# A context block on one core: exponentials kept in PSUM, one more slot for x, and the context added by ScalarE and GpSimd

## The edit

- `exps` is gone: the exponentials are written over the logits in PSUM, and VectorE's products read them there. TensorE may now write a logits buffer only when `chunk_pool` has read it (it waited for the exponential before).
- `products` has one buffer in place of two, and `chunk_pool` waits for the one before it.
- `xs` has 13 slots in place of 12.
- All second halves of the context are added by GpSimd, all first halves by ScalarE: four chunks (`LEAD`) ahead of the next sample's first exponential, the rest after the exponentials.
- The first group of sample 0 and of the last sample is stored in two pieces. The last group of each sample, and group 0, are loaded in two pieces; the other groups of sample 0, in two pieces before, in one.
- The maximum over chunks (`top`) is taken before the last two `chunk_pool`, and ScalarE's `chunk_weights` comes right after the sample's own exponentials.
- TensorE does `map_pooled` of the sample before ahead of chunk 0 (it came after chunk 0), and `w2` is transposed after chunk 5 of sample 0 (it was after chunk 0).
- The hardware loops are unrolled: no `Fori`, all addresses and counts are constants.

```diff
-    SLOTS = 12
-    EXP_BUFS = 2
+    SLOTS = 13
+    LEAD = 4
+    W2_AT = 5
...
-        exps = sb("exps", [P, EXP_BUFS, CHUNK])
-        products = sb("products", [P, EXP_BUFS, HALVES, CHUNK])
+        products = sb("products", [P, HALVES, CHUNK])
...
+    def load_in_pieces(j):
+        return j < PER or j % GROUPS == GROUPS - 1
+
+    def store_in_pieces(j):
+        return j == 0 or j == LAST * GROUPS
...
+            for j in range(SLOTS):
+                if j == SLOTS - 1:
+                    sp.wait_ge(w2_transposed, HALVES * HALVES)
+                load(j)
+            for j in range(TOTAL):
+                store(j)
+                if j > 0 and j - 1 + SLOTS < TOTAL:
+                    sp.wait_ge(slot_stored[(j - 1) % SLOTS], stores_signalled(j - 1))
+                    load(j - 1 + SLOTS)
...
         @block.gpsimd
+            for n in range(SAMPLES):
+                pool.wait_ge(context_ready, n + 1)
+                for k in range(CHUNKS):
+                    nc.gpsimd.tensor_scalar(resident(n, k, 1), resident(n, k, 1), context[:, n % ROUND, 1:2], None,
+                                            ALU.add).then_inc(second_half_added, 1)
...
         @block.tensor
-                wait(pe, exp_ready, CHUNKS * n + k + 1 - LOGIT_BUFS)
+                if c >= LOGIT_BUFS:
+                    pe.wait_ge(chunk_pooled, c + 1 - LOGIT_BUFS)
...
+            for n in range(SAMPLES):
+                if n > 0:
+                    map_pooled(n - 1)
+                for k in range(CHUNKS):
+                    chunk_logits(n, k)
+                    if n == 0 and k == W2_AT:
+                        transpose_w2()
...
         @block.scalar
-                wait(act, chunk_pooled, c + 1 - EXP_BUFS)
-                nc.scalar.activation(exps[:, k % EXP_BUFS, :], logits[:, (r * CHUNKS + k) % LOGIT_BUFS, :], ACT.Exp,
+                nc.scalar.activation(logits[:, c % LOGIT_BUFS, :], logits[:, c % LOGIT_BUFS, :], ACT.Exp,
...
+            for n in range(SAMPLES):
+                if n > 0:
+                    for k in range(LEAD):
+                        add_context(n - 1, k)
                 for k in range(CHUNKS):
+                    chunk_exp(n, k)
+                    if n > 0 and k + LEAD < CHUNKS:
+                        add_context(n - 1, k + LEAD)
+                chunk_weights(n)
             for k in range(CHUNKS):
-                add_context(LAST, LAST % ROUND, k, halves=HALVES - 1)
+                add_context(LAST, k)
...
         @block.vector
+                if c > 0:
+                    dve.wait_ge(chunk_pooled, c)
+                dve.wait_ge(exp_ready, c + 1)
                 for h in range(HALVES):
-                    last = nc.vector.scalar_tensor_tensor(out=products[:, k % EXP_BUFS, h, :],
-                                                          in0=resident(r, k, h), scalar=1.0,
-                                                          in1=exps[:, k % EXP_BUFS, :], op0=ALU.mult, op1=ALU.mult,
-                                                          accum_out=pools[:, r, h, k:k + 1])
+                    last = nc.vector.scalar_tensor_tensor(out=products[:, h, :], in0=resident(n, k, h), scalar=1.0,
+                                                          in1=logits[:, c % LOGIT_BUFS, :], op0=ALU.mult,
+                                                          op1=ALU.mult, accum_out=pools[:, n % ROUND, h, k:k + 1])
```

More of the change, by code:

```diff
@@ L15, in context_block_kernel @@
     HALVES = C // P
+    BANK = 512
     CHUNK = 1024
@@ L20, in context_block_kernel, with turn, second_pieces, stores_signalled @@
     GROUPS = H * W // GROUP
-    SLOTS = 12
-    BANK = 512
+    TOTAL = SAMPLES * GROUPS
+    SLOTS = 13
     LOGIT_BUFS = 3
-    EXP_BUFS = 2
     ROUND = 3
+    LEAD = 4
     WARM_UPS = 12
     DONE = 16
-    LAG = 1
-    TOTAL = SAMPLES * GROUPS
     LAST = SAMPLES - 1
-    assert (ROUND * GROUPS) % SLOTS == 0 and (ROUND * CHUNKS) % LOGIT_BUFS == 0
-    assert CHUNKS % EXP_BUFS == 0 and LAST % ROUND == 0
+    W2_AT = 5
     x_v = x.rearrange("n (h p) a b -> p n h (a b)", p=P)
     out_v = out.rearrange("n (h p) a b -> p n h (a b)", p=P)
+    def load_in_pieces(j):
+        return j < PER or j % GROUPS == GROUPS - 1
+    def store_in_pieces(j):
+        return j == 0 or j == LAST * GROUPS
+    def turn(j):
+        return j // SLOTS + 1
+    def second_pieces(j):
+        return sum(1 for i in range(j % SLOTS, j + 1, SLOTS) if load_in_pieces(i))
+    def stores_signalled(j):
+        return DONE * sum(PER if store_in_pieces(i) else 1 for i in range(j % SLOTS, j + 1, SLOTS))
     with ExitStack() as ctx:
@@ L69, in context_block_kernel @@
         mapped = ctx.enter_context(nc.psum_tensor("mapped", [P, BANK], F32))
-        first_bank_loaded = sem("first_bank_loaded")
         w1_loaded = sem("w1_loaded")
@@ L82, in context_block_kernel @@
         w2_copied = sem("w2_copied")
[L83 to L86, removed]
+        first_bank_loaded = sem("first_bank_loaded")
+        slot_loaded = [sem(f"slot_loaded{s}") for s in range(SLOTS)]
+        second_loaded = [sem(f"second_loaded{s}") for s in range(SLOTS)]
+        slot_stored = [sem(f"slot_stored{s}") for s in range(SLOTS)]
         logits_ready = sem("logits_ready")
@@ L97, in context_block_kernel, with resident @@
         context_ready = sem("context_ready")
-        group_added = [sem(f"group_added{g}") for g in range(GROUPS)]
-        last_added = [sem(f"last_added{k}") for k in range(PER)]
+        first_half_added = sem("first_half_added")
+        second_half_added = sem("second_half_added")
         block = ctx.enter_context(nc.Block())
-        def slot(r, g):
-            return (r * GROUPS + g) % SLOTS
-        def resident(r, k, h, part=slice(0, CHUNK)):
+        def resident(n, k, h, lo=0, hi=CHUNK):
+            j = n * GROUPS + k // PER
@@ L110, in resident @@
             at = k % PER * CHUNK
[L111 to L123, removed]
+            return xs[:, j % SLOTS, h, at + lo:at + hi]
@@ L125, in _ @@
         @block.sync
         def _(sp):
[L128 to L167, removed]
-                    sp.wait_ge(w2_transposed, HALVES * HALVES)
[L169 to L189, removed]
+            def load(j):
+                n, g = divmod(j, GROUPS)
+                s = j % SLOTS
+                if j == 0:
+                    sp.dma_start(xs[:, s, :, 0:BANK], x_v[:, n, :, 0:BANK]).then_inc(first_bank_loaded, DONE)
+                    sp.dma_start(xs[:, s, :, BANK:CHUNK], x_v[:, n, :, BANK:CHUNK]).then_inc(slot_loaded[s], DONE)
+                elif load_in_pieces(j):
+                    sp.dma_start(xs[:, s, :, 0:CHUNK],
+                                 x_v[:, n, :, g * GROUP:g * GROUP + CHUNK]).then_inc(slot_loaded[s], DONE)
+                else:
+                    sp.dma_start(xs[:, s], x_v[:, n, :, g * GROUP:(g + 1) * GROUP]).then_inc(slot_loaded[s], DONE)
+                if load_in_pieces(j):
+                    sp.dma_start(xs[:, s, :, CHUNK:GROUP],
+                                 x_v[:, n, :, g * GROUP + CHUNK:(g + 1) * GROUP]).then_inc(second_loaded[s], DONE)
@@ new lines, in store @@
+            def store(j):
+                n, g = divmod(j, GROUPS)
+                s = j % SLOTS
+                if store_in_pieces(j):
+                    for k in range(PER):
+                        sp.wait_ge(first_half_added, j * PER + k + 1)
+                        sp.wait_ge(second_half_added, j * PER + k + 1)
+                        sp.dma_start(out_v[:, n, :, g * GROUP + k * CHUNK:g * GROUP + (k + 1) * CHUNK],
+                                     xs[:, s, :, k * CHUNK:(k + 1) * CHUNK]).then_inc(slot_stored[s], DONE)
+                else:
+                    sp.wait_ge(first_half_added, (j + 1) * PER)
+                    sp.wait_ge(second_half_added, (j + 1) * PER)
+                    sp.dma_start(out_v[:, n, :, g * GROUP:(g + 1) * GROUP], xs[:, s]).then_inc(slot_stored[s], DONE)
@@ new lines, in _ @@
+            for j in range(SLOTS):
+                if j == SLOTS - 1:
+                    sp.wait_ge(w2_transposed, HALVES * HALVES)
+                load(j)
[4 more added lines that the diff above has]
+                    load(j - 1 + SLOTS)
+            for j in range(TOTAL - SLOTS, TOTAL):
+                sp.wait_ge(slot_stored[j % SLOTS], stores_signalled(j))
@@ L202, in transpose_w2 @@
                 pe.wait_ge(w2_loaded, DONE)
-                pe.wait_ge(identity_made, 1)
                 for ch in range(HALVES):
@@ L207, in transpose_w2, with chunk_logits, map_pooled @@
                                             w2_rows[:, oh, ch * P:(ch + 1) * P], identity).then_inc(w2_transposed, 1)
[L209 to L212, removed]
-                wait(pe, exp_ready, CHUNKS * n + k + 1 - LOGIT_BUFS)
+            def chunk_logits(n, k):
+                c, j = n * CHUNKS + k, n * GROUPS + k // PER
+                if k % PER == 0 and j > 0:
+                    pe.wait_ge(slot_loaded[j % SLOTS], DONE * turn(j))
```

(102 more changed lines are left out.)

25 lines of the change are left out of this document (12 added, 13 removed).

## The program it belongs to

```python
def _L0_conv_ref(x, w1, b1, w2, b2):
    n, c, h, w = x.shape
    xf = x.reshape(n, c, h * w)
    logits = jnp.einsum('ncs,c->ns', xf, w1) + b1
    attn = jax.nn.softmax(logits, axis=-1)
    pooled = jnp.einsum('ncs,ns->nc', xf, attn)
    ctx = jnp.einsum('oc,nc->no', w2, pooled) + b2
    return x + ctx[:, :, None, None]
```

## Baseline

| | before |
|---|---|
| time, median of 3 runs | 1321.28 us (1320.74 to 1325.41) |
| time of the profiled execution | 1320.31 us, span 1318.5 us |
| busy PE / DVE / ACT / POOL | 77% / 71% / 63% / 0% |
| bytes moved by DMA | 537.62 MB, mean 408 GB/s |
| chain that ended last | DMA 64%, PE 12%, DVE 9%, ACT 6% |
| adds on ScalarE | 496 of 128x1024, 539.2 us |

### One profiled run, no edit

The page is one execution under the profiler, slowest core; times in us unless marked ns, Lnnn a source line. Parts: engine busy times, 40 slices in busy tenths (PEclk is TensorE's granted clock), DMA queues, the critical chain, the costliest instruction groups (busy, mean ns, idle before and its releaser), DMA issues.

```text
span 1318.5 us, 9024 instructions
## 1 busy us (share of the span) xinstructions
PE 1015.7 (77%) x2204; PEld 430.7 (33%) x2204; DVE 931.7 (71%) x1701; ACT 828.4 (63%) x1025; POOL 0.7 (0%) x6
## 2 busy tenths in 40 slices
PE   8987787788788787878788868678878778877830
PEld 4433333333333233333333323233333333333310
DVE  5977677767767776776668677767676677677670
ACT  2367665766667666666657657666576676666661
POOL 0000000000000000000000000000000000000000
PEclk9989899998889998988989999999899899899875
DMA  9949999999999999999999999999999999999979
GB/s 353 416 172 408 424 425 426 427 426 420 427 426 415 427 427 427 416 403 426 400 428 422 420 426 395 427 420 427 385 427 425 384 427 428 417 427 411 427 289 406
DMA packets 73365, 537.62 MB, mean 408 GB/s; under 512 B 4960, under 2 KB 5216, under 8 KB 10080
## 3 DMA queue, kind: packets, MB, share of 16 engines
q1 hardware_dynamic: 72352, 536.89, 98.1%
q10 hardware_dynamic: 960, 0.26, 0.1%
HBM read 268.70 MB, written 268.44 MB: 407 GB/s over the span
## 4 chain that ended last, share of the span: by engine, by line
DMA 64%; PE 12%; DVE 9%; issue 7%; ACT 6%; ACTq 0%; SPq 0%; DVEq 0%
DMA out_dram<-xs 32%; DMA xs<-in_x_dram 31%; PE logits L219 11%; DVE products L323 6%; ACT xs L277 5%; DVE logits L316 3%; DMA xs<-in_L_conv_w_dram 1%; ACT exps L264 1%; PE mapped L230 0%; SPq L137 0%; ACT weights L270 0%; DVE weighted L336 0%; ACTq L37 0%; SPq L154 0%; PE transposed L206 0%
## 5 line engine op out<-in xcount | busy, mean ns | idle before, releaser
L219 PE MATMUL logits<-xs,neg_w 128*128 128x512 f32 x2048 | 994.9, 643 | 225.7 <-DMA xs<-in_x_dram 171.1
L219 PEld LDWEIGHTS logits<-xs,neg_w 128*128 128x128 f32 x2048 | 409.3, 205 | 797.8 <-issue 646.1
L323 DVE SCALAR_TENSOR_TENSOR products<-xs,exps 128x1024 f32<-128x1024 f32 x512 | 604.8, 1220 | 7.8 <-issue 7.8
L277 ACT ACTIVATE xs<-xs,context 128x1024 f32<-128x1024 f32 x496 | 539.2, 1137 | 35.5 <-DVE context L348 35.5
L316 DVE TENSOR_SCALAR_CACHE_REDUCE logits<-logits,neg_b 128x1024 f32<-128x1024 f32 x256 | 330.3, 1290 | 310.6 <-PE logits L219 310.4
L264 ACT ACTIVATE exps<-logits,neg_max 128x1024 f32<-128x1024 f32 x256 | 284.8, 1113 | 362.3 <-DVE logits L316 362.2
L264 ACT ACTIVATION_READ_ACCUMULATOR exps<-logits,neg_max 128x1 f32 x256 | 49.3, 193 | 0.0
L270 ACT ACTIVATE weights<-neg_max,neg_top 128x16 f32<-128x16 f32 x16 | 4.9, 307 | 62.6 <-DVE neg_top L331 62.6
L323 DVE DVE_READ_ACCUMULATOR products<-xs,exps 128x1 f32 x512 | 42.1, 82 | 0.0
L230 PE MATMUL mapped<-pooled,w2T 128*128 128x1 f32 x128 | 18.6, 266 | 29.1 <-DVE weighted L336 29.1
L316 DVE DVE_READ_ACCUMULATOR logits<-logits,neg_b 128x1 f32 x256 | 36.2, 141 | 0.0
(11 more groups left out here) (13 smaller groups left out, 9.0 us busy)
## 6 DMA issues: line engine op xcount, KB each, us to landing
out_dram<-xs SPq DMA_DIRECT2D x127, 2048.0 KB, 15.8
xs<-in_x_dram SPq DMA_DIRECT2D x120, 2048.0 KB, 14.8
xs<-in_x_dram SPq DMA_DIRECT2D x15, 1024.0 KB, 18.5
out_dram<-xs SPq DMA_DIRECT2D x2, 1024.0 KB, 4.8
xs<-in_x_dram SPq DMA_DIRECT2D x2, 512.0 KB, 5.0
xs<-in_L_conv_w_dram ACTq DMA_DIRECT2D x1, 256.0 KB, 10.4
w_cols<-in_L_conv_w_dram ACTq DMA_DIRECT2D x1, 1.0 KB, 4.4
neg_b<-in_L_conv_b_dram ACTq DMA_DIRECT2D x1, 0.5 KB, 6.8
```

What stands on the lines that cost most here:

```text
L219: last = nc.tensor.matmul(logits[:, buf, part], neg_w1[:, h, :], resident(r, k, h, part), start=(h == 0), stop=(h == HALVES - 1))
L277: nc.scalar.activation(resident(r, k, h), resident(r, k, h), ACT.Identity, bias=context[:, r, h:h + 1], scale=1.0).then_inc(added, 1)
L323: last = nc.vector.scalar_tensor_tensor(out=products[:, k % EXP_BUFS, h, :], in0=resident(r, k, h), scalar=1.0, in1=exps[:, k % EXP_BUFS, ...
```

## Measured

Faster: a run takes 0.85% less time than it did.

The changed kernel takes 1311.0 us (median of 7 runs, 1306.47 to 1314.7) against 1322.28 us (1320.74 to 1325.41) for the kernel before: a ratio of 0.9915, 95% interval 0.9894 to 0.9936, or 11.3 us less. The execution that the profile shows is the longest of the seven: 1314.7 us, with a span of 1312.8 us. Against the profiled execution of before it is only 5.6 us shorter, so the two pages side by side show half of the gain, and where the other half lies no trace shows.

What follows compares the result with a forecast made beforehand. The prediction took the DMA engines to bound the kernel, with gains only in two traffic holes: 9 us net at the start and 6 us at the end, so 1321.3 - 15 = 1306 us, range 1297 to 1315.

Steps and rivals of the forecast that it cites:

- a smaller hole in the traffic at the start: 60 to 90 us, 18.3 us idle with all 12 slots full before sample 0's context: net gain of 9 us.
- one at the end: 1255 to 1280 us, 10 us idle before the last context: one more store left and a two-piece last group win 6 us.
- the change moves the same bytes, so I expect nothing there: Middle, 90 to 1255 us: DMA engines busy all the time at 419 GB/s, so no gain.
- The 13th slot: Start: 2.1 MB more to load in the hole, worth 5.0 us at 419 GB/s.
- The first store was to come 4 us sooner after the context: Start: 1 MB can go after one add on each engine, about 1.3 us after the context instead of 5.4.
- the idle time behind it: Start: some 3 us of idle time behind the first store, expected to close too.
- The 3 us that a slower sample 0 was to cost: Sample 0: TensorE waits for the pooling and products read PSUM, estimated at 0.2 us a chunk, 3 us lost.
- up to 2.4 us a chunk it stays behind the stores: GpSimd's add, priced by no row: up to 2.4 us a chunk it was expected to stay behind the stores.
- The prediction's way to a slower kernel: GpSimd add of about 3.5 us: last 16 outlast stores by some 17 us; about 1332 us; slower by over 0.5%: 0.07.
- Its other half: In the slower-kernel case, VectorE's products (1220 ns) are slowed beside GpSimd, part of the about 1332 us.

## Review

### Why the prediction was right, and for reasons of which half were wrong

The time, 1311.0 us, lies in the range of 1297 to 1315 and 5 us above the likeliest case of 1306. The direction was right. The sum behind it had two terms, a smaller hole in the traffic at the start (9 us) and one at the end (6 us). The first was won in part, the second was turned into a loss by the GpSimd adds, and the largest effect found, that of the loops, wasn't in the sum. That the total came out 5 us off is in part luck: an unforeseen gain and an unforeseen loss stood against each other.

**The largest single cause of the gain, by the runs, is that the loops of the compute engines are gone.** With the kernel before kept as it was and only the loops of TensorE, ScalarE and VectorE unrolled, the ratio was 0.989 (0.9864 to 0.9916), over 13 us less, more than the whole change brings; with only the loop of the load and store queue unrolled it was 1.0002. That this gain came in full in the changed kernel isn't shown: no run kept the loops in it. Held against a steady 428 GB/s, the profiled execution before fell short by 26.9 us in the first 100 us, by 23.0 in the middle and by 12.6 in the last 90. With only the compute loops unrolled the middle lost 9.1 us. The changed kernel's profiled execution lost 20.9, 19.4 and 16.3: 6 us won at the start, 3.6 in the middle, 3.7 lost at the end. It is the longest of seven runs, 3.7 us above their median, and three kernels near to it, all without loops, lost 7.2 to 12.7 us in the middle. So the middle's gain is real in those, and what it is in the median run of the changed kernel stays open.

The step that failed was "the change moves the same bytes, so I expect nothing there", said of the middle from 90 to 1255 us because the DMA engines' busy share was 1.01. That share hides a slower rate: the middle moved 419 GB/s and steady stretches 428. The page before showed it in its 40 slices, with 395, 385 and 384 among the 427s:

```profile
GB/s 353 416 172 408 424 425 426 427 426 420 427 426 415 427 427 427 416 403 426 400 428 422 420 426 395 427 420 427 385 427 425 384 427 428 417 427 411 427 289 406
```

The row that pointed at the loops was on that page too: VectorE's products had 7.8 us of idle time put down to "issue". These are four turns of the loop, 1.9 to 2.0 us each, just ahead of a sample's context, for which the next store waits. In the kernel before 120 stores waited for ScalarE's adds, so such a delay went straight into the issue of the stores; how it lowers the rate for 20 us afterwards is not shown. The Trainium skill, "Runtime: NRT & Kernel Launch", section "Instruction fetch mechanics", says that a taken branch whose target isn't in the engine's two-page instruction window forces a fetch of the target before execution goes on. The trace agrees as far as it goes, with 1.9 us on VectorE at each turn and none in the unrolled kernels; that the wait is a fetch is not shown. Nor was it tried which of the three engines' loops counts most, and the part of the loss that lies in samples without a turn (4.8 of 12.8 us) is shown only to go with the loops.

**The start: 9 us predicted, 6 us measured in the profiles** (idle time from 60 to 90 us fell from 18.3 to 12.3 us). The 13th slot brought what was said of it there, 5 us: with 12 slots in the changed kernel the hole was 18.0 us. The first store was to come 4 us sooner after the context and came 2.3 us sooner (3.3 us behind the context's start in place of 5.6), and the idle time behind it did not close, since the second group waited for GpSimd until 87.43 us. The 3 us that a slower sample 0 was to cost were well sized: from the first product to the last pass 55.0 us in place of 51.9 (3.8 us a chunk on average, before 3.5). But the first product came 1.7 us earlier, and the first context, at 75.72 us, only 0.9 us later than before. Reading PSUM is not what slows it: the products took 1217 ns against 1220 ns. That TensorE's wait for the pooling does is likely and was not tried alone.

**The end: 6 us predicted, 4 us lost.** Ahead of the last context the prediction was near: the hole nearly closed, and in the last 45 us before it the traffic rose from 351 to 394 GB/s, worth 4.5 us. Behind the context it lost 8.5 us. The step that failed is "up to 2.4 us a chunk it stays behind the stores", by which I left the GpSimd add out of the likeliest case for want of a row. It takes 2.84 us. The 16 last adds take 45.2 us and pace the last stores; from last context to end it took 52.4 us, before 43.6. With these 16 adds alone moved to VectorE (750 ns each) it took 46.5 us, and the kernel ran at a ratio of 0.9831 against 0.9915, 1297.9 us. The prediction's way to a slower kernel was therefore real in kind, with 2.84 us in place of 3.5, and was outweighed by the other gains. Its other half, that VectorE's products would be slowed beside GpSimd, did not come: 1217 ns. The Trainium skill, "SBUF — State Buffer", section "SBUF: two separate sides", states that VectorE meets GpSimd at the shared port in a two-port mode or with two SBUF inputs. The trace agrees for one SBUF and one PSUM input, which is how the products read now; no run here shows the other case.

**GpSimd and the relief of ScalarE.** Taking half of the adds off ScalarE (its busy share fell from 63% to 44%) won nothing that could be measured. With ScalarE doing both halves of all samples but the last, the changed kernel ran at 0.9806, 1294.1 us, the fastest of all, and the hole at the start was 9.9 us. Against the kernel before with all loops unrolled its profile won 7.9 us in the first 100 us and 3.9 in the last 90: 12 of the 15 us that the prediction had for start and end, once neither the loops nor GpSimd stand in the comparison. The Trainium skill, "GPSIMD Engine Reference", section "4.1 Engine selection", calls GpSimd roughly line-rate for one input against VectorE; here the measurement decides otherwise: 2844 ns for the add that takes VectorE 750 ns and ScalarE 1136 ns.

**The account.** By the differences of ratios, times 1322: the loops -13.6 us; the 13th slot -5.8 us; the last adds on GpSimd +11 us (6 of them seen in the traces at the end); the other adds on GpSimd +3 us, within the intervals. These give -5 us, and the measured change is -11.3 us. Each term is uncertain by 4 to 7 us, and the sum supposes that they don't bear on one another, so the 6 us between them are not clear of noise. They would fall to the parts that no run took alone: the exponentials in PSUM, stores and last groups in pieces, the four adds ahead, and the order around the context. What these bring stays open.

### What to carry to other kernels

A DMA busy share of 1.00 isn't full traffic: compare the GB/s of the middle with its best stretches, and follow each dip to the first wait ahead of it. Small "issue" times in the row of an instruction that stands at a loop's first line, ahead of a handover on which the next transfers wait, are worth an unrolled build before anything is redesigned. One traced execution of a kernel whose runs spread over 8 us can hide such a gain: the changed kernel's did. And an idle engine is free only where its work has slack: before moving work to it, ask at which place the work has none, here the last sample and the first.

### What the hardware showed that I had not expected

The DMA engines showed as fully busy while they moved much less. Two windows of 5 us of the kernel before, behind the loop turn at 545 us:

```profile
560.00:565.00 5.00, 3.13 (x7) 1.20 (x6) 5.00 (x9) 4.78 (x7) 0.00 (x0) 0.92 1.01 383
565.00:570.00 5.00, 5.00 (x10) 1.99 (x10) 1.45 (x3) 1.42 (x2) 0.00 (x0) 0.74 1.00 315
```

The last two columns are the DMA share and GB/s. Each packet took longer: at the same full share 458 packets went in the 10 us from 560 us and 555 in the 10 us from 500 us, of 7.6 and 7.7 KB on average. Such dips also stand in samples without a loop turn (364 GB/s from 640 to 650 us) and late in the changed kernel (387 GB/s from 940 to 950 us). Why the packets slow down is open. GpSimd's add took 2838 to 2854 ns in all 256 cases, beside a busy VectorE as well as in the last 45 us, where VectorE does nothing.
